# Next batch's tokens loaded and normalised in the second layer's gate/up, transposed in the first four tiles of its down stage

### Which function is being tuned?

```python
x = L0_attn_tokens                                            # (2, 1024, 512)
x = x + _layernorm(_L0_attn_ref(_layernorm(x, axis=-1), ...), axis=-1)
x = x + _layernorm(_L0_ffn_ref(_layernorm(x, axis=-1), ...), axis=-1)
x = x + _layernorm(_L1_attn_ref(_layernorm(x, axis=-1), ...), axis=-1)
x = x + _layernorm(_L1_ffn_ref(_layernorm(x, axis=-1), ...), axis=-1)

def _L1_ffn_ref(x, gate_w, up_w, down_w, gate_s, up_s, down_s):
    ...
    g = jnp.einsum('th,ih->ti', xf, gate_w) * gate_s          # INTER = 1408
    u = jnp.einsum('th,ih->ti', xf, up_w) * up_s
    hdn = jax.nn.silu(g) * u
    out = jnp.einsum('ti,hi->th', hdn, down_w) * down_s
```

### Which lines change?

The eight loads of the next batch's tokens are issued ahead of gate/up's remaining weight loads, after a wait for the last transposes of the output stage, and have a slot each. Statistics and moments on VectorE come into the gate/up loop at blocks 4 to 7, and the normalisation on ScalarE at blocks 6 to 9. In the down stage the transposes and their splits remain, two token tiles behind each of the first four down tiles. The first head's weights of the next batch are fetched at tile 4 instead of tile 1, and their buffer moves up by half a tile row to make room for the slots.

```diff
--- before.py
+++ after.py
@@ -1284,7 +1284,7 @@
                 act.wait_ge(self.W.s_const, self.W.const_count)
             act.activation(self.sil[n % 2][:], self.gu_ps[(n + self.flip) % 2][0][:], ACT.Silu, scale=self.W.scales[:, 0, i:i + 1]).then_inc(self.s_sil, 1)
 
-    def scalar(self, act, begun=0, last=None):
+    def scalar(self, act, begun=0, last=None, between=None):
         if begun == 0:
             self.hi_gu(act, 0)
             self.hi_gu(act, 1)
@@ -1297,6 +1297,8 @@
         self.silu(act, 3)
         for i in range(2, KI):
             self.silu(act, 2 * i)
+            if between:
+                between(act, i)
             if i + 1 < KI:
                 self.hi_gu(act, i + 1)
             self.hi_down(act, i)
@@ -1346,7 +1348,7 @@
                                  scalar=1.0 if self.fp4 else self.W.scales[:, 1, i:i + 1], in1=self.sil[n % 2][:],
                                  op0=ALU.mult, op1=ALU.mult).then_inc(self.s_h, 1)
 
-    def vector(self, dve, begun=0, last=None):
+    def vector(self, dve, begun=0, last=None, between=None):
         if begun == 0:
             self.decode(dve, 0)
             self.lo_gu(dve, 0)
@@ -1364,6 +1366,8 @@
             if i + 1 < KI:
                 self.decode(dve, i + 1)
             self.product(dve, 2 * i)
+            if between:
+                between(dve, i)
             if i + 1 < KI:
                 self.lo_gu(dve, i + 1)
             self.lo_down(dve, i)
@@ -1506,35 +1510,39 @@
     def __init__(self, e):
         self.e = e
 
+    def load(self, sp):
+        for i in range(NT):
+            self.e.load(sp, i)
+
+    def normalised(self, act, i):
+        for t in {6: (0, 1), 7: (2, 3), 8: (4, 5), 9: (6, 7)}.get(i, ()):
+            self.e.hat(act, t)
+
+    def moments(self, dve, i):
+        if i in (4, 6):
+            self.e.statistics(dve, i // 2 - 2)
+        if i in (5, 7):
+            self.e.moments(dve, i // 2 - 2)
+
     def sync(self, sp, t):
-        if t == -1:
-            for i in range(self.e.SLOTS):
-                self.e.load(sp, i)
-        if t == 1:
+        if t == NT // 2:
+            sp.wait_ge(self.e.s_tr, NT)
             self.e.fetch(sp)
-        if t == 3:
-            for i in range(self.e.SLOTS, NT):
-                self.e.load(sp, i)
-
-    TRANSPOSED = {2: (0, 1), 3: (2, 3), 5: (4, 5), 6: (6, 7)}
+
+    def tiles(self, t):
+        return (2 * t, 2 * t + 1) if 0 <= t < NT // 2 else ()
 
     def tensor(self, pe, t):
-        for i in self.TRANSPOSED.get(t, ()):
+        for i in self.tiles(t):
             self.e.transposes(pe, i)
 
     def scalar(self, act, t):
-        for i in self.TRANSPOSED.get(t, ()):
+        for i in self.tiles(t):
             self.e.xt_hi(act, i)
-        for i in {1: (0, 1), 2: (2, 3), 4: (4, 5), 5: (6, 7)}.get(t, ()):
-            self.e.hat(act, i)
 
     def vector(self, dve, t):
-        for i in self.TRANSPOSED.get(t, ()):
+        for i in self.tiles(t):
             self.e.xt_lo(dve, i)
-        if t in (0, 3):
-            self.e.statistics(dve, t // 3)
-        if t in (1, 4):
-            self.e.moments(dve, t // 3)
 
 
 def layer1_heads(nc, st, mem, late, K, qkv_proj, down, fill_ps, p1_ps, p2_ps, sum_ps):
@@ -2089,7 +2097,7 @@
         sb("tokens", [P, H0 * N])
         X = nc.sbuf_base - 4 * H0 * N
         K["oT"] = Region(nc, X, "held").sb("oT", [P, NT, H0, P])
-        SPARE, LAST = KI * N, 14 * N
+        SPARE, LAST = KI * N, 14 * N + N // 2
         K["w_raw"] = Region(nc, X, "held", LAST).sb("w_raw", [P, KD, 2 * HW])
         K["ctx"] = Region(nc, X, "held").sb("ctx", [P, NT, D])
         LATE = 6 * N
@@ -2223,7 +2231,7 @@
                                  [*y_ps, *gu_ps[1], *gu_ps[0]], tr_ps, x_sb, gu)
                 ds, s_ds = down_st.sb("down_s", [P, D]), down_st.sem("ds")
                 if b + 1 < B:
-                    enter = EnterTokens(st.part("in" + "ab"[b + 1]), Region(nc, X, "in" + "ab"[b + 1], SPARE), tr_ps, K, tile_of(x0, b + 1), first_head)
+                    enter = EnterTokens(st.part("in" + "ab"[b + 1]), Region(nc, X, "in" + "ab"[b + 1], SPARE), tr_ps, K, tile_of(x0, b + 1), first_head, slots=NT)
                     ahead = EnterAhead(enter)
                 else:
                     enter, ahead = None, Extra()
@@ -2243,6 +2251,9 @@
                     def _(sp):
                         out1.sync(sp)
                         sp.dma_start(ds[:], T["down_s"].unsqueeze(0).to_broadcast([P, D])).then_inc(s_ds, 16)
+                        if enter:
+                            sp.wait_ge(out1.s_tr, NT)
+                            ahead.load(sp)
                         gu.sync(sp, begun=2)
                         out1.stored(sp)
                         down.sync(sp)
@@ -2259,13 +2270,13 @@
                     @block.scalar
                     def _(act):
                         out1.scalar(act)
-                        gu.scalar(act, begun=1, last=first_hi)
+                        gu.scalar(act, begun=1, last=first_hi, between=ahead.normalised if enter else None)
                         down.scalar(act)
 
                     @block.vector
                     def _(dve):
                         out1.vector(dve)
-                        gu.vector(dve, begun=1, last=first_lo)
+                        gu.vector(dve, begun=1, last=first_lo, between=ahead.moments if enter else None)
                         down.vector(dve)
```

### Where does the old version spend its time?

How to read it: one execution, slowest core, us unless ns; L and a number is a source line. 1 busy time by engine, 2 the same in 40 slices (tenths; PEclk the granted TensorE clock), 3 DMA queues, 4 the chain that set the end, 5 groups by cost and what they waited for, 6 DMA issues and landing times. The chain is left out here.

```text
span 3270.8 us, 51263 instructions
## 1 busy us (share of the span) xinstructions
PE 3082.1 (94%) x18400; PEld 2492.1 (76%) x18400; DVE 2130.5 (65%) x5251; ACT 1576.9 (48%) x2551; POOL 76.0 (2%) x156
## 2 busy tenths in 40 slices
PE   6999999999998999989979999999999989999899
PEld 6999999987876444468779999999878764444687
DVE  5777777776765666452657777777767656674535
ACT  4555555553232666632235555555532326666322
POOL 0000000000001011000000000000000010110000
PEclk9999999999999788989989999999999997899899
DMA  1000000012420000032210000000124200000321
GB/s 55 20 20 19 19 19 19 20 49 62 120 76 20 1 1 1 1 103 68 78 33 21 20 19 19 19 19 20 49 62 119 76 20 1 1 1 1 103 68 55
DMA packets 119017, 122.60 MB, mean 37 GB/s; under 512 B 24641, under 2 KB 82753, under 8 KB 118849
## 3 DMA queue, kind: packets, MB, share of 16 engines
q1 hardware_dynamic: 118848, 120.39, 12.3%
HBM read 103.59 MB, written 16.78 MB: 37 GB/s over the span
## 5 line engine op out<-in xcount | busy, mean ns | idle before, releaser
L663 PE MATMUL heads0b_fill<-heads0b_w,xT_hi 128*128 128x384 f32 x1024 | 265.8, 340 | 11.7 <-DVE heads0b_w L937 11.7
L663 PE MATMUL heads0a_fill<-heads0a_w,xT_hi 128*128 128x384 f32 x1024 | 265.8, 340 | 1.0 <-DVE xT_lo L299 1.0
L702 PEld LDWEIGHTS heads0b_agg_ps<-heads0b_vn,heads0b_attn 128*128 128x128 f32 x2048 | 244.9, 193 | 14.8 <-DVE heads0b_attn L980 5.3
L702 PEld LDWEIGHTS heads0a_agg_ps<-heads0a_vn,heads0a_attn 128*128 128x128 f32 x2048 | 244.9, 193 | 14.7 <-DVE heads0a_attn L980 5.3
L702 PE MATMUL heads0b_agg_ps<-heads0b_vn,heads0b_attn 128*128 128x128 f32 x2048 | 251.0, 277 | 5.2 <-DVE heads0b_attn L980 2.9
L702 PE MATMUL heads0a_agg_ps<-heads0a_vn,heads0a_attn 128*128 128x128 f32 x2048 | 251.0, 277 | 5.1 <-DVE heads0a_attn L980 2.9
L980 DVE TENSOR_TENSOR heads0b_attn<-heads0b_aff 128x1024 f32<-128x1024 f32 x128 | 156.7, 1224 | 112.4 <-PE heads0b_agg_ps L702 67.7
L980 DVE TENSOR_TENSOR heads0a_attn<-heads0a_aff 128x1024 f32<-128x1024 f32 x128 | 156.7, 1224 | 110.9 <-PE heads0a_agg_ps L702 67.3
L663 PEld LDWEIGHTS heads0b_fill<-heads0b_w,xT_hi 128*128 128x128 f32 x1024 | 184.5, 190 | 13.5 <-DVE heads0b_w L937 12.1
L663 PEld LDWEIGHTS heads0a_fill<-heads0a_w,xT_hi 128*128 128x128 f32 x1024 | 184.1, 189 | 3.0 <-DVE xT_lo L299 1.2
L663 PE MATMUL heads0a_fill<-heads0a_w,xT_lo 128*128 128x384 f32 x512 | 172.3, 337 | 0.0
(11 more groups left out here) (526 smaller groups left out, 7297.9 us busy)
## 6 DMA issues: line engine op xcount, KB each, us to landing
heads0a_w_raw<-in_Wkv SPq DMA_DIRECT2D x15, 384.0 KB, 4.2
heads0b_w_raw<-in_Wkv SPq DMA_DIRECT2D x15, 384.0 KB, 4.2
gu0a_raw_gu<-in_gu_words SPq DMA_DIRECT2D x11, 512.0 KB, 4.5
gu0b_raw_gu<-in_gu_words SPq DMA_DIRECT2D x11, 512.0 KB, 4.6
out0a_wo_raw<-in_Wo SPq DMA_DIRECT2D x16, 256.0 KB, 4.1
out0b_wo_raw<-in_Wo SPq DMA_DIRECT2D x16, 256.0 KB, 4.0
heads0a_w_raw<-in_Wqg SPq DMA_DIRECT2D x15, 256.0 KB, 3.6
heads0b_w_raw<-in_Wqg SPq DMA_DIRECT2D x15, 256.0 KB, 3.6
```

What stands on the lines that cost most here:

```text
L663: mm = pe.matmul(out, xT[x][:, k, j * P:(j + 1) * P], w[y][:, k, :], start=(k == 0 and (x, y) == PAIRS[0]), stop=(k == KD - 1 and (x, y) = ...
L702: mm = pe.matmul(agg_ps[:, t, :], attn[j % 2][:, t * P:(t + 1) * P], vn[e][:, j, :], start=(j == 0 and t % HALF == 0), stop=(j == NT - 1), ...
```

### How fast was the old version?

| | before |
|---|---|
| time, median of 3 runs | 3280.76 us (3262.83 to 3286.78) |
| profiled execution, its own time | 3272.87 us |
| span of its profile | 3270.8 us |
| PE (TensorE matmul) busy | 3082.1 us, 94% |
| DVE (VectorE) busy | 2130.5 us, 65% |
| ACT (ScalarE) busy | 1576.9 us, 48% |
| DMA engines, mean traffic | 37 GB/s |

### What did the forecast say?

TensorE was taken to set the pace in the down stage, with about 12 us removable. Sum: 3280.8 - 12 + 1 (buffer waits) + 3.5 (start of gate/up), about 3273 us; range 3257 to 3284 us, within 1% 0.94.

### What happened to the run time?

Run time stayed within half a per cent, down by 0.38%.

| | before | after |
|---|---|---|
| time, median (range) | 3279.72 us (3262.83 to 3288.98, 22 runs) | 3264.74 us (3255.37 to 3273.74, 22 runs) |
| ratio after to before | | 0.9962, 95% interval 0.9947 to 0.9976 |
| span of the profile | 3270.8 us | 3266.6 us |
| TensorE busy | 3082.1 us | 3084.0 us |
| first gate/up matmul behind the second set of transposes, to the first down matmul | 114.06 us | 117.29 us |

The kernel became a little faster: the ratio is worth 12.5 us of 3280, with an interval of 7.9 to 17.4 us (the medians lie 15.0 us apart). The two last rows of the table divide the profile where the change acts. Gate/up lost 3.2 us, the down stage gained 12.3 us, together 9.1 us.

The account below looks back on a forecast made before the run.

Parts of the forecast that it names:

- 12 us for the two together: Down stage: removable time, 8.0 us of transposes waiting for normalised tokens plus 4 us lost to the slow clock.
- its 4 us of busy time: Down stage: 49 us busy against an estimated 45 us for the same matmuls and transposes; 4 us go to the slow clock.
- forecast to fit under an item of gate/up: Gate/up: moved pieces of 2.5 to 3 us each fit just under the 5.6 us of an item.
- a stall of about 2 us: Start of gate/up: TensorE, done with the item at 1464.6, waits for a buffer freed near 1466.4.
- 1 to 2 us of slow clock: Start of gate/up: added time at a lower granted clock, on top of TensorE's stall of about 2 us.
- waits for the two transpose buffers: Down stage: two transposes per tile need buffers freed 8 to 9 us after a tile's product; at most 1 us in all.
- the sum: Whole kernel: 3280.8 - 12 + 1 + 3.5, about 3273 us.
- The strongest way to slower: Start of gate/up: token loads at half rate stall both next items 6 to 8 us each, slower clock behind; about 3286 us.

### Why was the prediction right, and where it was too small?

The prediction was 3273 us, within 1% and in a range of 3257 to 3284 us; measured were 3264.74 us, a ratio of 0.9962 (0.9947 to 0.9976). It forecast the direction and the mechanism, and undersized the gain: 7.5 us against 12.5 us (7.9 to 17.4); the two traces show 9.1 us where the change acts.

- **The main cause: TensorE waited in the down stage for normalised tokens, and no longer does.** In the kernel before, two groups of transposes waited 8.0 us in all for ScalarE's normalisation, which waited 2.94 us each time for a chain of moments (2.8 us long) behind a down tile's own chain on VectorE. Behind each wait TensorE ran at a lower granted clock (0.91 and 0.95 over the 20 us around them, 1.00 in the changed kernel). From the first down matmul to the next batch's first matmul the kernel before took 87.51 us and the changed one 75.23; idle time fell by 8.1 us, busy time for the same 297 instructions by 4.2. The prediction said 12 us for the two together, and 12.3 came. It put its 4 us of busy time down to the slow clock alone; 0.6 of the 4.2 were waits for the second of two token tiles inside two groups of transposes.
- **Which part of the change does it.** With the transposes of the changed kernel put back at their old tiles the stretch took 75.38 us; with ScalarE's normalisation also back at its old place, 76.73; in the kernel before with only the loads moved, 89.39 and the same 8.0 us of waits. So 10.8 us (from the 87.51) to 12.7 us (from the 89.39) belong to statistics and moments leaving VectorE's queue in the down stage. The new tiles for the transposes, the most visible part of the change, give 0.15 us.
- **Where the moved work went.** It was forecast to fit under an item of gate/up, of 5.6 us, and it did: the moments of 2.8 us left 1.06 us before the next item needed its weights, and TensorE had no wait in those blocks.
- **The price at the start of gate/up.** Forecast were a stall of about 2 us, because the first down weights would land 8.9 us after the last transposes behind 2.1 MB of tokens, and 1 to 2 us of slow clock. ScalarE got them 9.7 us after the token loads began, TensorE stalled 2.04 us, and the stretch lost 3.2 us. That the stall agrees so well is in part luck: the weights came 0.8 us later than forecast, but the item before the stall also took 0.95 us longer than before, at a lower clock, and so hid that much of it. In three other kernels with the loads in front that item took its 7.4 us, the stall was 2.45 to 2.74 us with 1.5 us of slow clock behind it, and the stretch lost 4.2 to 4.5 us. With the token loads issued behind the weights of two more blocks the stall was gone and the loss was 0.95 us, in the same item, ahead of which no load had been moved; as the three kernels show, that rest does not come with the loads. The Trainium skill (DMA: Bandwidth & Descriptors, section Queues, rings and completion order) says that each DMA engine takes the descriptors of a queue in order; the traces agree, with weights that came 6.0 us after their own issue where they stood behind the tokens, and 2.7 us after it where the tokens were issued later.
- **The term that was wrong: waits for the two transpose buffers.** Up to 1 us was added for transposes that would wait for the splits of the pair before them, which free their buffers. There was none: the groups follow each other every 8.37 us with no idle time in front.
- **What stays open.** Without that 1 us the sum is 8.5 us, and the two traces show 9.1. Between that and the 12.5 of the ratio lies a difference that is smaller than the interval, so it need not have a cause. One candidate was seen: the prediction took 4 us for the slow clock from one trace of before, and the trace of the kernel with only the loads moved, which has the same waits, showed 1.9 us more. How often each occurs was not measured. The kernel before also had a median of 3267.24 us in a second set of runs, in which the changed kernel was not timed: 12.5 us below the first set, as much as the whole gain. So the direction and the mechanism are surer than the 12.5 us.

The strongest way to slower that was named, token loads at half their rate with stalls of 6 to 8 us at two items, did not come: only one item stalled. The tokens and the weights behind them moved at 135, 266, 351 and 250 GB/s in the four slices from 1462.6 us on (traffic of the kernel after from 1385 to 1500 us, in 40 slices of 2.9 us):

```profile
GB/s 0 0 6 0 0 3 0 138 291 351 341 165 0 182 0 0 0 182 182 0 0 0 3 114 74 219 55 135 266 351 250 91 0 114 160 0 98 181 0 0
```

### What carries over to other kernels?

When an engine in the middle of a stage waits for a product of another engine's ordered queue, look for an earlier stage in which that queue idles, and move the longest link of the chain there first: here the statistics and moments brought at least seven eighths of the gain in the down stage. Count the slow clock behind each wait with the wait; here 8.0 us of waits had 3.4 us of it directly behind them. Loads that are moved earlier should be issued behind those that the next items need: 2.1 MB in front cost 2.3 us of the gain here, and more in three other traces.

### What did the runs show of the hardware that was not expected?

A part of the kernel that the change does not touch took times in the traces that differ by more than the change is worth. The first loads of the output stage, with the same instructions ahead of them (one buffer lies elsewhere), were issued at these times in the traces of before, of after and of the changed kernel with the transposes back at their old tiles:

```profile
1397.73 1.76 SPq L1096 DMA_DIRECT2D out1a_wraw<-in_Wo  x4
```

```profile
1405.58 1.76 SPq L1096 DMA_DIRECT2D out1a_wraw<-in_Wo  x4
```

```profile
1390.64 1.76 SPq L1096 DMA_DIRECT2D out1a_wraw<-in_Wo  x4
```

That is 15 us in all. After was 7.9 us later there than before, and so the spans (3270.8 and 3266.6) show less than half of what the stretches show. The slices of 1380 to 1400 us in before and after have

```profile
1380.00:1400.00 20.00, 14.26 (x112) 6.22 (x113) 2.30 (x6) 9.36 (x22) 0.00 (x0) 0.98 0.05 17
```

```profile
1380.00:1400.00 20.00, 17.60 (x82) 5.20 (x78) 0.00 (x0) 9.62 (x23) 0.00 (x0) 0.57 0.00 1
```

a granted clock of 0.98 and of 0.57, though they hold partly different work. Over 1300 to 1390 us it was 0.87 before, 0.78 after and 0.92 with the old tiles: the lower the clock, the later the loads. The same shows over whole executions: of the 29 runs of the kernel before in the second set the fastest (3254.30 us) had a mean granted clock of 0.960 and the slowest (3289.17 us) one of 0.944. So the clock goes with the time; what sets it apart in two executions was not traced. Stretches with the same ends compared kernels here to some tenths of a microsecond where TensorE kept its clock (75.23, 75.26 and 75.38 us for the down stage of three kernels); whole spans did not.
